# Linear attention of batch 0 moved among the expert products, batches 2 and 3 into the attention loop, media norm among the query tiles

## The edit

- Batch 0: its q and k are scaled after step 17, softplus runs around ScalarE's silus 38 and 40, the turn of q and the kv sum follow step 21, the two halves of the output steps 22 and 23, the norms steps 24 to 26, and the latents are transposed and split at step 30.
- Batch 1: scaled after step 28 and its softplus after the last silu; its turn and kv sum stand late in the prologue.
- Batch 2: its inverse root is taken as exp(-ln/2) on ScalarE and not by pow on GpSimd; scaling and softplus are in the prologue, turn and kv sum in loop step 1, slot 8.
- Batch 3: input, qkv, squares and root in the prologue; scaling in loop step 0, slot 4, softplus exp in (0, 7) and ln in (1, 7), turn and kv sum in (2, 8).
- VectorE empties the turned q of batches 2 and 3. The wide splits (high and low parts of the projection weights) run in a row, and each projection waits for its own split.
- The norm of the context (media) moves from before the query tiles to the tiles 1 and 2.

```diff
-D_INPUT, D_QKV, D_SUMS, D_NORMED = 1, 2, 3, 11
+D_INPUT, D_QKV, D_SUMS = 1, 2, 3
+SCALE_AT = {17: 0, 28: 1}
+SOFT0_EXP, SOFT0_LN = 38, 40
+KV0_AT, OD0_AT, NORM0_AT, LAT0_AT = 21, {22: 0, 23: 1}, {24: [0], 25: [1, 2]}, 30
...
+SCALE_STEP, SOFT_EXP_STEP, SOFT_LN_STEP, KV_STEPS = (0, 4), (0, 7), (1, 7), {(1, 8): 2, (2, 8): 3}
...
+        if (p, slot) in KV_STEPS:
+            t.setdefault(slot, []).extend([("qT", KV_STEPS[p, slot]), ("kv", KV_STEPS[p, slot])])
...
-PROLOGUE = ([("Q", 0), ("K", 0), ("Kt", 0), ("soft",), ("V", 0, 0), ("max", 0), ("max", 1), ("V", 0, 2), ("max", 2), ("max", 3),
-             ("V", 0, 4), ("max", 4), ("max", 5), ("V", 0, 6), ("max", 6), ("max", 7), ("V", 0, 8), ("max", 8), ("max", 9),
-             ("qT", 2), ("c", 0), ("kv", 2), ("Q", 1), ("qT", 3), ("K", 1), ("kv", 3), ("Kt", 1)])
+PROLOGUE = [("Q", 0), ("K", 0), ("Kt", 0), ("input",), ("scale",), ("V", 0, 0), ("max", 0), ("max", 1), ("qkv",), ("V", 0, 2), ("max", 2),
+            ("max", 3), ("V", 0, 4), ("max", 4), ("max", 5), ("Q", 1), ("V", 0, 6), ("max", 6), ("max", 7), ("squares",), ("roots",),
+            ("V", 0, 8), ("max", 8), ("max", 9), ("c", 0), ("K", 1), ("turn", 1), ("kv", 1), ("Kt", 1)]
...
# GpSimd
-            for b in range(B):
+            for b in range(B - 1):
+                if b == 2:
+                    rstd(("D", 0))
+                    rstd(("lat", 0))
                 rstd(("C", b))
                 if b < 2:
                     split_x(b + 2)
-                if b < B - 1:
                     invert(b)
...
-            split_wide(3)
-            split_wide(4)
-            rstd(("D", 0))
-            rstd(("lat", 0))
             split_lat(0)
-            split_wide(5)
-            split_wide(6)
+            rstd(("C", B - 1))
+            for n in range(3, 7):
+                split_wide(n)
...
# ScalarE, expert steps
+                if n == SOFT0_EXP:
+                    soft_exp(0)
+                if n == SOFT0_LN:
+                    soft_ln(0)
+                if n % HB == 1 and e_all == KV0_AT:
+                    evac(("qT", 0), QTD[:, 0, :])
+                if n % HB == 1 and e_all == LAT0_AT:
+                    latents(0)
...
# ScalarE, after the last silu
-            for b in range(2):
-                soft_exp(b)
-            for b in range(2):
-                soft_ln(b)
+            soft_exp(1)
+            soft_ln(1)
+            root_ln(2)
             last = B - 1
-            evac(("qT", 0), QTD[:, 0, :])
-            evac(("qT", 1), QTD[:, 1, :])
             act.wait_ge(v_full, LV["down", B - 1, E] + 1)
             act.wait_ge(wkv_in, 16)
-            split_wide(3)
-            split_wide(4)
-            evac(("xT", "D", last), XT[:, last, :])
-            qkv(last)
-            ...
-            split_wide(5)
-            split_wide(6)
-            latents(0)
+            for n in range(3, 7):
+                split_wide(n)
...
# ScalarE, prologue
+                elif key[0] == "input":
+                    evac(("xT", "D", last), XT[:, last, :])
+                    root_exp(2)
+                elif key[0] == "qkv":
+                    qkv(last)
+                elif key[0] == "turn":
+                    evac(("qT", key[1]), QTD[:, key[1], :])
+                elif key[0] == "roots":
+                    soft_exp(2)
+                    soft_ln(2)
+                    root_ln(last)
+                    root_exp(last)
...
# ScalarE, loop
+                    if (p, slot) == SOFT_EXP_STEP:
+                        soft_exp(B - 1)
+                    if (p, slot) == SOFT_LN_STEP:
+                        soft_ln(B - 1)
...
# VectorE, before and among the query tiles
-            dve.wait_ge(ctx_in, 16)
-            norm_stats(("media", 0), ctx_sb, rows=CK)
             norm_apply(("A", B - 1), Y[:, B - 1], xtile("A", B - 1))
-            norm_apply(("media", 0), ctx_sb, ctxn, rows=CK)
...
+                if tt == 1:
+                    dve.wait_ge(ctx_in, 16)
+                    norm_stats(("media", 0), ctx_sb, rows=CK)
+                elif tt == 2:
+                    norm_apply(("media", 0), ctx_sb, ctxn, rows=CK)
...
# VectorE, expert steps
+                if e_all == max(NORM0_AT) + 1:
+                    latent_norm(3, 0)
                 accumulate(e_all)
+                if e_all == KV0_AT:
+                    gather_lane(0)
+                if e_all in OD0_AT:
...
+                for i in NORM0_AT.get(e_all, []):
+                    latent_norm(i, 0)
...
+                if e_all in SCALE_AT:
+                    scale_qk(SCALE_AT[e_all])
...
# TensorE, expert steps and after them
+                if e_all == KV0_AT:
+                    turn_q(0)
+                    lane_v(("kv", 0), lambda bank: sum_kv(0, bank))
+                if e_all in OD0_AT:
+                    pe.wait_ge(a_free, LA["qT", 0] + 1)
+                    pe.wait_ge(kvb_ready, 1)
+                    lane_v(("oD", 0, OD0_AT[e_all]), lambda bank: half_d(0, OD0_AT[e_all], bank))
+                if e_all == LAT0_AT:
+                    latents(0)
...
-            for b in range(2):
-                turn_q(b)
-                lane_v(("kv", b), lambda bank: sum_kv(b, bank))
-            pe.wait_ge(a_free, LA["qT", 0] + 1)
-            pe.wait_ge(kvb_ready, 1)
-            for h in range(2):
-                lane_v(("oD", 0, h), lambda bank: half_d(0, h, bank))
-            input_d(B - 1)
-            qkv(B - 1)
-            latents(0)
...
-            pe.wait_ge(v_free, LV["oD", 0, 1] + 1)
+            pe.wait_ge(v_free, LV["down", B - 1, E] + 1)
             pe.wait_ge(silu_ready, B * EXPERTS * HB)
-            pe.wait_ge(wide_lo, 5)
+            pe.wait_ge(wide_lo, 3)
```

More of the change, by code:

```diff
@@ L50 @@
 SCALE_W = DW ** -0.5
-D_NORMS = [(kind, b) for b in range(4) for kind in ("D", "lat")]
+D_NORMS = [(kind, b) for b in range(1, B) for kind in ("D", "lat")]
 LN_KEYS = ([("A", b) for b in range(B)] + [("media", 0)] + [("B", b) for b in range(B)]
-           + [("C", b) for b in range(B)] + D_NORMS
+           + [("C", 0), ("C", 1), ("D", 0), ("lat", 0), ("C", 2), ("C", 3)] + D_NORMS
            + [("E", b) for b in range(B)] + [("F", b) for b in range(B)])
@@ L144, in lane_a_tasks @@
         t += [("xT", "D", b)] + [("qkv", b, i) for i in range(NT)]
-    t += [("qT", 0), ("qT", 1), ("xT", "D", B - 1)] + [("qkv", B - 1, i) for i in range(NT)] + [("latT", 0), ("qT", 2), ("qT", 3)]
+        if b == 1:
+            t += [("qT", 0)]
+    t += [("latT", 0), ("xT", "D", B - 1)] + [("qkv", B - 1, i) for i in range(NT)] + [("qT", 1)]
     t += [("xT", "F", b) for b in range(B - 1)]
@@ L173, in lane_v_tasks @@
             t += [("cb1",)]
-    t += [("kv", 0), ("kv", 1)] + [("oD", 0, h) for h in range(2)]
+        if e_all == KV0_AT:
+            t += [("kv", 0)]
+        if e_all in OD0_AT:
+            t += [("oD", 0, OD0_AT[e_all])]
     t += [("back", b) for b in range(B)]
@@ L226, in splits @@
             + [(key, 1) for key, _ in now if key[0] == "Kt"])
-PROLOGUE = ([("Q", 0), ("K", 0), ("Kt", 0), ("soft",), ("V", 0, 0), ("max", 0), ("max", 1), ("V", 0, 2), ("max", 2), ("max", 3),
-             ("V", 0, 4), ("max", 4), ("max", 5), ("V", 0, 6), ("max", 6), ("max", 7), ("V", 0, 8), ("max", 8), ("max", 9),
-             ("qT", 2), ("c", 0), ("kv", 2), ("Q", 1), ("qT", 3), ("K", 1), ("kv", 3), ("Kt", 1)])
+PROLOGUE = [("Q", 0), ("K", 0), ("Kt", 0), ("input",), ("scale",), ("V", 0, 0), ("max", 0), ("max", 1), ("qkv",), ("V", 0, 2), ("max", 2),
+            ("max", 3), ("V", 0, 4), ("max", 4), ("max", 5), ("Q", 1), ("V", 0, 6), ("max", 6), ("max", 7), ("squares",), ("roots",),
+            ("V", 0, 8), ("max", 8), ("max", 9), ("c", 0), ("K", 1), ("turn", 1), ("kv", 1), ("Kt", 1)]
+NO_PROJ = ("max", "scale", "input", "qkv", "turn", "squares", "roots")
 EPILOGUE = [("oT", PAIRS - 1), ("yE", B - 1)]
 def proj_tasks():
-    t = [key for key in PROLOGUE if key[0] not in ("max", "soft", "qT")]
+    t = [key for key in PROLOGUE if key[0] not in NO_PROJ]
     for p in range(STEPS):
@@ L693, in _ @@
                     twins(key)
-                elif key == ("kv", B - 1):
-                    pool.wait_ge(pj_full, PJ["kv", B - 1] + 1)
-                    settled(pool.memset(VXA[:, 1, :, :, DW:DW + 1], 1.0))
             pool.wait_ge(v_free, LV["cb1",] + 1)
@@ L703, in _ @@
                             twins(key)
+                    if KV_STEPS.get((p, slot)) == B - 1:
+                        pool.wait_ge(pj_full, PJ["kv", B - 1] + 1)
+                        settled(pool.memset(VXA[:, 1, :, :, DW:DW + 1], 1.0))
                     if p in LAT_STEPS and slot == 7:
@@ L837, in split_wide, with soft_exp, soft_ln, latents @@
                 act.activation(WIDE[n][1], WIDE[n][0], ACT.Copy).then_inc(wide_hi, 1)
+            def soft_exp(b):
+                act.wait_ge(qkn_ready, b + 1)
+                act.activation(QD[:, b], QD[:, b], ACT.Exp).then_inc(spe_ready, 1)
```

(178 more changed lines are left out.)

## What the kernel has to compute

```python
x = _layernorm(x + _L0_attn_ref(x))                    # cosine attention
x = _layernorm(x + _L0_xattn_ref(x, ctx, ctx, ...))    # 16 heads of 8, 77 keys
x = _layernorm(x + _L0_ffn_ref(x, ...))                # 8 experts top-2 + shared, hidden 256
x = _layernorm(x + _L1_attn_ref(x, W_qkv))             # linear attention, below
x = _layernorm(x + _L1_xattn_ref(ctx, x, ...))         # latents = x; keys = media + latents; 16 heads of 64
x = _layernorm(x + _L1_ffn_ref(x, ...))                # coupling net, 3 cycles

def _L1_attn_ref(x, W_qkv):
    q, k, v = heads(x @ W_qkv.T)                       # 16 heads of 8
    q = softplus(_l2_normalize(q)); k = softplus(_l2_normalize(k))
    kv = einsum('bhnd,bhnc->bhdc', k, v) * scale
    ksum = sum(k, axis=2) + EPS
    norm = 1.0 / einsum('bhnd,bhd->bhn', q, ksum)
    return einsum('bhnd,bhdc,bhn->bhnc', q, kv, norm)
```

## Baseline

| | |
|---|---|
| time, median of 3 | 1117.17 us (1117.06 to 1117.23) |
| the profiled execution: own time, span | 1118.83 us, 1117.1 us |
| TensorE busy | 1032.1 us, 92% |
| VectorE busy | 733.3 us, 66% |
| ScalarE busy | 503.9 us, 45% |
| GpSimd busy | 248.7 us, 22% |
| mean granted TensorE clock | 0.974 of full speed |
| chain that ended last | PE 82%, DVE 9%, ACT 5% |

### One profiled run, no edit

How to read it: one execution, slowest core, us unless ns; L and a number is a source line. 1 busy time by engine, 2 the same in 40 slices (tenths; PEclk the granted TensorE clock), 3 DMA queues, 4 the chain that set the end, 5 groups by cost and what they waited for, 6 DMA issues and landing times.

```text
span 1117.1 us, 18196 instructions
## 1 busy us (share of the span) xinstructions
PE 1032.1 (92%) x6782; PEld 880.4 (79%) x6782; DVE 733.3 (66%) x1724; ACT 503.9 (45%) x933; POOL 248.7 (22%) x308
## 2 busy tenths in 40 slices
PE   6859889999998599999999999999999999999884
PEld 3647678888886378999999999999999999999521
DVE  5876867655566668778767667658576657763236
ACT  4336554333235554544434444434444434543373
POOL 7111410054736222212121111112111111110001
PEclk9979999999999699999999999999999999999997
DMA  7100000000001000000000000000000000000001
GB/s 235 8 1 1 1 1 1 1 1 2 1 1 38 0 1 2 1 2 1 1 1 1 1 1 2 1 2 2 1 2 1 2 1 1 2 1 1 1 0 38
DMA packets 16130, 10.14 MB, mean 9 GB/s; under 512 B 9207, under 2 KB 15275, under 8 KB 15531
## 3 DMA queue, kind: packets, MB, share of 16 engines
q1 hardware_dynamic: 16043, 8.97, 2.8%
HBM read 7.61 MB, written 1.05 MB: 8 GB/s over the span
## 4 chain that ended last, share of the span: by engine, by line
PE 82%; DVE 9%; ACT 5%; issue 2%; DMA 1%; POOL 1%; POOLq 0%; ACTq 0%; DVEq 0%
PE PS L1481 79%; PE PS L1493 2%; PE PS L1852 1%; DVE st L1009 1%; DVE BIG L1103 1%; DVE mx L1100 1%; DVE KB L1313 1%; DVE X_EVEN L1020 1%; DVE X_ODD L1020 1%; ACT BIG L731 1%; ACT REG L971 1%; DVE mv L1012 0%; ACT BIG L761 0%; DMA QB<-crow 0%; ACT BIG L739 0%
## 5 line engine op out<-in xcount | busy, mean ns | idle before, releaser
L1481 PEld LDWEIGHTS PS<-VXA,BIG 128*128 128x128 f32 (+1 forms) x3136 | 400.4, 191 | 26.7
L1481 PE MATMUL PS<-VXA,BIG 128*128 128x65 f32 (+2 forms) x3136 | 395.4, 271 | 0.0
L945 ACT ACTIVATE BIG<-PS 128x512 f32<-128x512 f32 (+1 forms) x320 | 189.8, 593 | 228.5 <-PE PS L1481 227.8
L1369 DVE TENSOR_REDUCE mxm<-PS 128x1 f32<-128x512 f32 x256 | 170.7, 688 | 83.0 <-PE PS L1481 78.0
L1481 PE MATMUL PS<-QA,KA 128*128 128x512 f32 (+1 forms) x320 | 145.1, 454 | 0.3
L1481 PE MATMUL PS<-QB,KB 128*128 128x512 f32 (+1 forms) x320 | 125.9, 393 | 0.0
L1481 PE MATMUL PS<-KA,QA 128*128 128x512 f32 (+1 forms) x512 | 116.3, 331 | 0.9 <-POOL KA L677 0.6
L677 POOL CAST KA<-KA 64x78 fp32r<-64x78 f32 (+1 forms) x128 | 54.9, 429 | 220.9 <-ACT KA L918 217.3
L1481 PEld LDWEIGHTS PS<-KA,QA 128*128 128x128 f32 x512 | 87.4, 191 | 21.0 <-DVE mxm L1369 1.7
L918 ACT ACTIVATE KA<-PS,b1s 64x78 fp32r<-64x78 f32 (+1 forms) x128 | 64.3, 502 | 84.2 <-PE PS L1481 82.6
L677 POOL CAST QB<-QA 64x512 fp32r<-64x512 f32 x64 | 39.0, 609 | 257.4 <-ACT QA L918 257.2
(11 more groups left out here) (256 smaller groups left out, 1511.4 us busy)
## 6 DMA issues: line engine op xcount, KB each, us to landing
X_EVEN<-in_x SPq DMA_DIRECT2D x4, 256.0 KB, 3.9
VXA<-in_L_ffn_Wg SPq DMA_DIRECT2D x1, 1024.0 KB, 6.1
VXA<-in_L_ffn_Wu SPq DMA_DIRECT2D x1, 1024.0 KB, 8.0
VXA<-in_L_ffn_Wd SPq DMA_DIRECT2D x1, 1024.0 KB, 9.8
REG<-in_L_xattn_Wkv SPq DMA_DIRECT2D x1, 1024.0 KB, 4.9
QB<-crow SPq DMA_DIRECT2D x64, 2.0 KB
out<-X_EVEN SPq DMA_DIRECT2D x4, 256.0 KB, 2.3
wq1s<-in_L_xattn_Wq SPq DMA_DIRECT2D x1, 512.0 KB, 8.3
```

Of the source, the lines that this page charges most:

```text
L945: act.activation(PX[0:rows, g % 4, :], PS[0:rows, g % 2, :], ACT.Exp, scale=SCALE_W).then_inc(pw_ready, 1)
L1369: dve.tensor_reduce(mxm[:, p % 2, h, m:m + 1], PS[:, 2 + g % 2, :], AX.X, ALU.max).then_inc(mu_free, 1)
L1481: return pe.matmul(dst, lhsT, rhs, start=start, stop=stop, **kw)
```

## Measured

Change in run time: -0.33%.

The changed kernel takes 1113.44 us (median of 7, 1112.35 to 1114.44) against 1117.17 us (median of 7): ratio 0.9967, interval 0.9957 to 0.9977, so 3.7 us faster. 1108.5 us was forecast, with a range up to 1113.

A forecast was written before the change was run, and what follows sets the result against it. The prediction saw a serial relay at the seam between experts and attention loop, with TensorE full in the loop (199.79 of 200 us). Terms: -19 + 6 + 5 = -8, giving 1108.5 us, range 1101 to 1113.

The forecast's parts named there:

- The seam, forecast -18: Between expert products and attention loop: query product about 20 us earlier, prologue perhaps 2 us longer, gain 18 us.
- the first query product would come about 20 us sooner: At the seam: last down product and first wide splits done near 350 and 353 us, query product about 20 us before 374.0.
- the prologue grow by 2 us: Prologue: batch 3's input, qkv and roots inside, VectorE and ScalarE near 18 to 20 us each, perhaps 2 us longer.
- The clock, which the forecast thought might no longer fall: TensorE, at half clock at the seam: some more gain than -8 if the clock no longer falls; no size given.
- The products moved into full stages, forecast +6: Where TensorE is full: about 3 us among the experts, 3 us for batches 2 and 3 in the loop.
- The stalls, forecast +5: Table loads on ScalarE, 1.3 us each, in bursts estimated at 1 to 1.5 us of stall each, 5 us in all.
- four bursts on ScalarE with a pair of table loads each: Pairs around silu twice and exp twice; each burst about 4 us of ScalarE against two banks of cover.
- The context's norm, forecast -1: Media norm leaves a VectorE-only stretch (apply 1.02 us), returns among tiles with slack: gain 1 us.
- The rival that the forecast named: Inserted bursts stall pipelined stages 5 us each, longer ScalarE-serial prologue gives back 10 us: about 1121 us; slower 0.04.

## Afterwards

### Why the prediction missed: the sign was right, the size half

**The main cause.** The change is 3.7 us faster mostly through its smallest part, because what the seam between experts and attention loop won was paid back in the two stages beside it. Moving the context's norm among the query tiles, made alone in the old kernel, gave 2.9 us (ratio 0.9971, interval 0.9958 to 0.9985; the whole change 0.9967, interval 0.9957 to 0.9977, so the share has its own uncertainty). All that was moved around the seam brought 1.6 us by the profile: the seam became 16.2 us shorter (55.28 to 39.05), the expert stage 7.8 us longer (177.76 to 185.58) and the loop 6.8 us longer (634.03 to 640.87). TensorE's idle time over the three stages is the same to 0.1 us: it was moved, not removed. A detail of the placing matters as much as the whole: with batch 0's softplus five silus later and nothing else changed, the kernel took 1109.8 us, 7.6 us less than the old one, and the three stages together 862.8 us (867.1 in the old kernel, 865.5 in the changed one). Of what it gained over the changed kernel 1.65 us lie in the expert stage, as the placing explains, and 1.6 us in the loop, where TensorE's clock stayed up; that the placing did this too is not shown.

**The seam, forecast -18, measured -16.2.** The forecast said that the first query product would come about 20 us sooner and the prologue grow by 2 us. From the last silu to the first query product it took 29.5 us and now takes 5.1, 24.4 less. But from there to the loop's first exp it took 25.8 us and now 34.0, 8.2 more. So the sum came out near by luck: two errors, of 4.4 and of 6.2 us, offset each other. The forecast had added up each engine's own work, 18 to 20 us, and let it overlap. From the first query product on VectorE and ScalarE were busy 26.2 and 21.8 of 34.0 us, and the prologue is a relay. TensorE waits 4.5 us for VectorE's low part of Q there, and 3.0 us for GpSimd's first low part of the key weights. The 4.5 us follow from a norm apply of 1.11 us that took 5.14 beside GpSimd's four weight splits:

```profile
357.87 4.95 POOL L634 TENSOR_TENSOR WKVLO<-REG,WKVHI 128x512 fp32r<-128x512 f32 x4
357.94 5.14 DVE L1045 TENSOR_SCALAR X_ODD<-Y,mv,rs 128x128 f32<-128x128 f32 x4 [1.12 <-POOL rs L586]
```

A kernel in which the splits wait for the norm wasn't tried, so how much of the 4 us it would return is open. The clock, which the forecast thought might no longer fall, was 0.78 in the seam before and after.

**The products moved into full stages, forecast +6, measured about 6.** TensorE's busy time grew by 3.3 us among the experts and by 3.8 us in the loop. In the loop 3.05 us of it are the moved work: so much more was an execution with this work and full clock busy (635.93 us) than one with the work put back into the prologue and full clock (632.88). Quartering the two kv sums in the loop gave 1.0 us back, from busy time alone. This step held: in these two stages, which TensorE fills, moved work cost close to its duration.

**The stalls, forecast +5, measured +7.6 of idle time and 1.6 of slow clock. This is the step that failed most, in size and in mechanism.** The forecast had four bursts on ScalarE with a pair of table loads each, two around silu and two around exp, stalling by 1 to 1.5 us apiece.

- Experts, +4.5 us of idle time. Without table loads (softplus of batch 0 replaced by the identity) the stage gave back 2.6 us. With the softplus five silus later it gave back 1.65 us: at its first place ScalarE stood 4.03 us in the stream of silus, waiting for a scaling that VectorE has only behind a norm, a wait that the forecast didn't have. So the loads cost half their 5.1 us, and the place in the queue up to 1.65 us; the two weren't tried together, so whether they add is open.
- Loop, +3.0 us of idle time. There is one pair of loads there and not two, as the exp of the softplus follows the attention's exp without one. With batch 3's softplus replaced by the identity both loads were gone and nothing came back: idle time 3.36 us for 3.34, and 6.70 us for 6.68 over the two slots around them; ScalarE merely waited longer for TensorE. The idle time is made of TensorE's waits for VectorE, 1.7 us for evictions of one of two projection banks (three products now follow each other in one slot) and 1.1 us for the low part of K, delayed by 1.8 us of scaling; the profile names both. That these waits are the cause is read from the trace; the one run without them has all of the loop's part taken out (idle time 0.40 us).
- Slow clock, 1.6 us. After the 1.1 us wait TensorE's clock fell in the changed kernel (0.83 over ten microseconds); the same loop with the clock up took 1.6 us less, with a deeper fall 1.4 to 1.5 us more. The forecast priced no such fall.

**The context's norm, forecast -1, measured -2.9.** Only its apply was counted. The larger part was an apply that ran at 3.03 instead of 1.11 us because the context's norm and a residual sum kept GpSimd busy at the same moment.

**The loop's part as a whole** paid nothing that the times show: put back into the prologue, it gave 7.6 us back in the loop (1.6 of it slow clock) and made the seam 9.1 us longer, and the kernel took 1114.3 us with a ratio of 0.9968 to the old one, as the change itself (0.9967). The rival that the forecast named, bursts that stall by 5 us each and a prologue that gives back 10 us, was right in direction: the two stages and the prologue together gave back 14.7 + 8.2 us against 24.4 won. It stayed just short of turning the sign.

### What to carry to other kernels

Work taken out of a serial seam is best put where the engine that bounds the stage is idle. In the two stages here, which TensorE filled to 98% or more, it cost close to its full duration, and about as much again in waits that it brought. When a step is put into another engine's stream, look up when its input is ready there: a softplus of 1.2 us held the silus for 4 us, since its operand stood behind a norm, and the kernel with this softplus five silus later gained 7.6 us and not 3.7 (1.65 us of the difference are explained). And where several things are moved at once, time the small one alone: here it was worth 2.9 us. When two executions of one stage are compared, look at the granted clock too: with the same instructions the loop took between 639.3 and 642.4 us.

### What the runs showed of the hardware

**VectorE and GpSimd.** Four fp32 applies of 128x128, SBUF to SBUF, take 1.11 us alone, 2.05 us beside one GpSimd subtraction of 1.27 us, 3.03 us beside 2.3 us of GpSimd's work, and 5.14 us beside 4.95 us of it. The second of these is from the expert stage of the changed kernel:

```profile
262.29 1.27 POOL L621 TENSOR_TENSOR XLO<-XT,XHI 128x512 fp32r<-128x512 f32 x1
262.36 2.05 DVE L1045 TENSOR_SCALAR X_ODD<-Y,mv,rs 128x128 f32<-128x128 f32 x4 [1.12 <-POOL rs L586]
```

The shapes are the same in all four; the excess (0.9, 1.9, 4.0 us) grows with GpSimd's time. The Trainium skill, page "SBUF — State Buffer", section "SBUF: two separate sides", says that a GpSimd instruction and a VectorE instruction in a two-port mode take a shared pair of ports under an exclusive lock for the whole instruction, and the other one blocks. The rows agree with that in kind; in which mode these applies ran no row shows.

**Table loads.** Each switch took 1.28 us in these traces, with the next activation starting within 0.1 us of the load's end. The Trainium skill, page "ScalarE activation tables: per-element evaluation and per-set limits", section "What a function is on this engine", gives 1283 ns between functions of different sets; the traces agree.

**TensorE's clock shortly after the seam.** In the first step of the loop TensorE waits 1.1 us for the low part of K. Two kernels with the same loop code differ there. Busy time by stretch, the kernel after, then the one with the softplus five silus later:

```profile
399.00:409.00 10.00, 8.87 (x54) 8.00 (x53) 6.72 (x14) 4.66 (x10) 1.54 (x4) 0.83 0.01 2
```

```profile
397.00:407.00 10.00, 8.88 (x67) 8.15 (x65) 6.93 (x16) 4.97 (x10) 1.11 (x3) 1.00 0.01 2
```

In the first the granted clock is 0.83 on average, that is part of the time at 1.2 GHz, and 54 products are done; in the second it stays at 2.4 GHz and 67 are done. After the same wait the product of keys and queries takes

```profile
404.37 0.70 PE L1516 MATMUL PS<-QA,KA 128*128 128x512 f32 x1
```

and in the other kernel

```profile
401.70 0.48 PE L1516 MATMUL PS<-QA,KA 128*128 128x512 f32 x1
```

The wait costs 1.3 us where the clock holds, and 2.9 us where it falls; this is the 1.6 us that the loop differs by between these two kernels. Three more kernels have the same code up to this point. With the kv sums quartered the clock after the wait was 0.83 too; without table loads for batch 0 and for batch 3 it was 0.75, and the loop was busy 639.06 and 638.90 us (637.53 in the changed kernel, 635.93 where the clock held). So it fell in four executions of five, and not equally far. Why isn't settled: the kernel whose clock held and the changed one had both run at 0.66 in the ten microseconds before the loop.
